# Dealing the maximum chunks otherwise over the groups of heads of a gated cross-attention block

**Profiler page.** How to read it: one execution, slowest core, us unless ns; L and a number is a source line. 1 busy time by engine, 2 the same in 40 slices (tenths; PEclk the granted TensorE clock), 3 DMA queues, 4 the chain that set the end, 5 groups by cost and what they waited for, 6 DMA issues and landing times. The chain is left out here.

```text
span 1018.7 us, 16080 instructions
## 1 busy us (share of the span) xinstructions
PE 871.4 (86%) x4883; PEld 363.1 (36%) x4960; DVE 716.6 (70%) x2488; ACT 565.9 (56%) x1044; POOL 275.1 (27%) x342
## 2 busy tenths in 40 slices
PE   4268489999995898999989999999888998868887
PEld 2125244343232343432324433322222333334556
DVE  1559288778884676878857776888688881369774
ACT  2200255666664556667645566766576767747440
POOL 9317134424100444141014343210000142060100
PEclk9569699999997999999989999999799999979999
DMA  7454932123814321238153110570701400020001
GB/s 244 121 145 86 166 112 75 48 63 91 133 25 97 116 81 48 61 75 143 32 114 115 33 41 7 109 138 2 184 5 50 150 15 12 1 75 1 21 22 42
DMA packets 50751, 78.97 MB, mean 78 GB/s; under 512 B 13245, under 2 KB 40001, under 8 KB 49217
## 3 DMA queue, kind: packets, MB, share of 16 engines
q1 hardware_dynamic: 45480, 67.37, 28.1%
q0 software_dynamic: 2528, 7.25, 2.1%
q10 hardware_dynamic: 2648, 3.20, 1.0%
HBM read 58.04 MB, written 19.55 MB: 76 GB/s over the span
## 5 line engine op out<-in xcount | busy, mean ns | idle before, releaser
L820 DVE CUSTOM_DVE_ANT_0 junk<-ps,bias 128x401 bf16<-128x401 f32 (+1 forms) x1024 | 535.0, 573 | 172.5 <-PE ps L1129 168.6
L782 ACT ACTIVATE probs<-ps 128x512 f32<-128x512 f32 (+1 forms) x832 | 446.2, 601 | 276.0 <-PE ps L1152 214.7
L1129 PE MATMUL ps<-kst,qst 112*128 112x401 bf16 (+1 forms) x1024 | 347.4, 345 | 42.6 <-DMA qst<-qparts_d 16.8
L1152 PE MATMUL ps<-qst,kst 128*128 128x512 bf16 (+1 forms) x759 | 289.9, 387 | 36.1 <-issue 13.5
L1169 PE MATMUL ps<-probs,vals 128*32 128x512 f32 (+1 forms) x1664 | 223.7, 610 | 3.0 <-ACT probs L782 3.0
L1129 PEld LDWEIGHTS ps<-kst,qst 112*128 112x128 bf16 x1024 | 100.5, 98 | 316.0 <-DVE cmax L820 231.8
L1152 PEld LDWEIGHTS ps<-qst,kst 128*128 128x128 bf16 (+1 forms) x832 | 83.5, 101 | 137.4 <-ACT probs L782 62.9
L820 DVE DVE_READ_ACCUMULATOR2_ANT cmax<- 128x1 f32 x1024 | 84.3, 82 | 0.0
L632 POOL TENSOR_SCALAR kp<-kf 128x512 bf16<-128x512 f32 (+1 forms) x31 | 41.2, 1328 | 144.6 <-ACT kf L746 123.4
L643 POOL DMA_DIRECT2D heads_d<-outs x16 | 9.9, 621 | 222.4 <-DVE outs L835 222.4
L1169 PEld LDWEIGHTS ps<-probs,vals 128*32 128x32 f32 (+1 forms) x1664 | 32.9, 108 | 63.5 <-issue 39.6
(11 more groups left out here) (148 smaller groups left out, 646.0 us busy)
## 6 DMA issues: line engine op xcount, KB each, us to landing
kst<-kparts_d SPq DMA_DIRECT2D x30, 400.2 KB
kparts_d<-kp SPq DMA_DIRECT2D x108, 64.0 KB
qst<-qparts_d SPq DMA_DIRECT2D x96, 64.0 KB
kst<-kparts_d SPq DMA_DIRECT2D x30, 200.1 KB
c_s<-in_ctx_dram SPq DMA_DIRECT2D x11, 512.0 KB, 4.1
m_s<-in_mask_BxSxS_ik_dram SPq DMA_DIRECT2D x12, 401.0 KB, 4.6
m_s<-in_mask_BxSxS_ik_dram SPq DMA_DIRECT2D x12, 399.5 KB, 4.7
heads_d<-outs POOLq DMA_DIRECT2D x16, 256.0 KB, 2.5
```

The lines of the kernel that those rows point to most:

```text
L782: nc.scalar.activation(probs[0:r, tile % PR, h, :], ps[0:r, BANK_S + n % RING_S, :], ACT.Exp, scale=SCALE).then_inc(exps, 1)
L820: nc.vector.tensor_tensor_reduce(junk[:, n % RING_C, 0:cn], ps[:, BANK_C + n % RING_C, 0:cn], bias[:, b % 2, qt, c0:c0 + cn], 1.0, LOWEST, ...
L1129: nc.tensor.matmul(ps[:, BANK_C + n % RING_C, 0:cn], qst[g][0:MAX_ROW, h, qt * P:(qt + 1) * P], kst[g][0:MAX_ROW, h, c0:c0 + cn], start=Tr ...
L1152: last = nc.tensor.matmul(ps[0:r, bank, :], kst[g][:, h, kt * P:kt * P + r], qst[g][:, h, :], start=True, stop=not mixed)
```

**Timings so far.**

| | before |
|---|---|
| time, median of 3 | 1023.47 us (1023.32 to 1026.55) |
| profiled execution, its own time | 1020.54 us |
| its span | 1018.7 us |
| TensorE busy | 871.4 us (86%) |
| VectorE busy | 716.6 us (70%) |
| ScalarE busy | 565.9 us (56%) |
| GpSimd busy | 275.1 us (27%) |
| mean granted TensorE clock | 0.939 |

**Reference program.**

```python
x = x + tanh(g_xattn) * xattn(layernorm(x), ctx, ctx, mask, ...)
x = x + tanh(g_ffn) * ffn(layernorm(x), w1, b1, w2, b2)
# xattn:
energy = einsum('bhqd,bhkd->bhqk', Q, K) * scale
energy = where(mask == 0, -1e9, energy)
attn = softmax(energy, axis=-1)
out = einsum('bhqk,bhkd->bhqd', attn, V)
return out.transpose(0, 2, 1, 3).reshape(B, S, HID) @ Wo + bo
```

**Change tried.** Far chunks are no longer 20 in every group: the groups of a batch take 28, 44, 28 and 20 of the group behind the next, and near chunks start where the group before left off. The chunks played in a batch's four groups are thus 72, 80, 48 and 56 in place of 64 each (92 in place of 84 in the very first group, 20 in place of 44 in the last batch's third). They are spread evenly over the 65 slots, where the divisor is now the larger of their number and 44, before of their number and 64. "T" still follows the last near chunk by 7 slots, and so moves with it.

```diff
-EARLY = 20
+FAR = (28, 44, 28, 20)
 LATE = 7
 SLOTS = 5 * KT
...
     gi = b * NG + g
-    first = 0 if gi == 0 else EARLY
+    first = 0 if gi == 0 else FAR[(gi - 1) % NG]
     near = [("C", gi + 1, m) for m in range(first, MC)] if gi + 1 < B * NG else []
-    far = [("C", gi + 2, m) for m in range(EARLY)] if gi + 2 < B * NG else []
+    far = [("C", gi + 2, m) for m in range(FAR[g])] if gi + 2 < B * NG else []
     chunks = near + far
     due = {}
+    spread = max(len(chunks), 44)
     for k, c in enumerate(chunks):
-        due.setdefault(k * SLOTS // max(MC, len(chunks)), []).append(c)
-    t_slot = (len(near) - 1) * SLOTS // max(MC, len(chunks)) + LATE
+        due.setdefault(k * SLOTS // spread, []).append(c)
+    t_slot = (len(near) - 1) * SLOTS // spread + LATE
     t_slot = min(t_slot, SLOTS - 12)
```

**Estimate beforehand.** It took in-order TensorE, waiting in the third group for the next batch's stack, as the main loss: 28 + 21 - 7.5 - 4, about +37 us, of which it took 35, giving 1058 us, range 1038 to 1074.

**After the run.** Change in run time: +5.8%.

| | before | after |
|---|---|---|
| time, median of 4 | 1023.39 us | 1081.27 us (1079.43 to 1086.93) |
| profiled execution, its own time | 1020.54 us | 1081.70 us |
| its span | 1018.7 us | 1079.9 us |
| mean granted TensorE clock | 0.939 | 0.915 |
| TensorE, VectorE, ScalarE busy | 871.4, 716.6, 565.9 us | 890.5, 719.5, 570.1 us |

The ratio is 1.0575, 95% interval 1.0524 to 1.0626: slower by 57.9 us, where +35 was forecast and the range ended at 1074. The work is the same, so the time went mostly into standing still and into a lower clock.

What follows compares the result with a forecast made beforehand.

Steps and rivals of the forecast that it cites:

- The main cause: Third group's first early chunk, at slot 27, waits about 12 us for the next batch's key and query stack.
- The third group's length: Third group of three batches: 48 us instead of 38.5, or +9.5 each, +28 in all.
- The wait: Third group: TensorE reaches the first early chunk after some 14 us, the stack lands after 26.5; about 12 us standing still.
- the rest of the group: Third group outside the wait: about 14 us ahead of it, 20 behind it, 2 more for a fallen clock.
- the clock's term: Third group: 2 us more for a granted TensorE clock that falls after the gap, as in the fourth group (0.93).
- the first group's term: First groups: 8 more chunks beside side work at about 0.22 us each, +1.8, four times.
- The second group's term: Second groups: 16 more chunks at about 0.22 us each, +3.5, four times.
- The gain where chunks are taken off: Fourth groups, 8 chunks fewer: -2.5 three times, -7.5; last batch's third group, 24 fewer: about -4.
- The other side: Stack lands earlier, no stall; moving chunks to groups where VectorE has slack gains about 7 us: 1016 us; over 0.3% faster, chance 0.06.

**Why the prediction was right in direction and short in size.**

**The main cause was foreseen.** The kernel became 57.9 us slower, and the largest part is a wait for a transfer: the third groups of the first three batches took 30.3 us more. The forecast said that the third group's first early chunk would meet the stack of the next batch before it had landed, and TensorE, which works in order, would stand some 12 us in each of three batches. It stood 10.8 to 11.1 us. The cause is the 44 early chunks of the group before: they leave the third group only 20 chunks to play ahead of that one. With all numbers kept and only the third group's early chunks set behind the stack's arrival the kernel took 1059.6 us, 21.7 less. With the 44 put back to 20 and the rest of the change kept it took 1048.0 us, 33.3 less, and the wait fell to 0.3 us. With the 44 alone it took 1073.2 us, 50.2 of the 57.9 us lost. The last two numbers hold the price of the second group's own chunks too: with the 44 alone the four second groups took 25.1 us more than before and the three third groups 24.9.

**The third group's length was nearly right**, +28 forecast and +30.3 measured, but two of its terms missed in opposite directions. The wait was 11 us where 12 were forecast, and the rest of the group 38.4 us where 36 were (14 up to the wait, 20 behind it and 2 for a lower clock). So 48 chunks took hardly less time than the 39.2 us of 64 before. The lower clock was in the sum with 2 us. It was 0.50 in part of the wait, where it costs nothing, and 0.66 in the 6 us behind it, which is about 2 us by that row; so the clock's term held there, and what else kept the group long is not shown. The mean clock of the third group was 0.89, 0.86 and 0.86 in the three batches, before 1.00. The Trainium skill, in "TensorE: Matmul & The Clock Gate", section "HAM oscillation — how this bites in real kernels", describes a kernel in which the wait for the next operand's transfer throttles TensorE again, so that each round of work begins at the low clock. This case's trace agrees: the first 6 us of work behind the wait were at 0.66.

**The step that failed is the first group's term**: "a chunk costs about 0.22 there: +1.8 for 8 more", four times, +7 in all. Measured were +23.7 (5.7 of them ahead of the first output copy, where the same code differed by 3.5 us between two runs). The price of a chunk was not what missed: in the one first group whose clock held (transposition back at slot 50, third batch) 8 chunks cost 2.1 us, 0.26 each. That 0.22 came so near is partly luck, since it was worked out from a first group at a clock of 0.95 against one at 1.00. Two things were missing from the sum:

- The transposition of the maxima moved from slot 50 to slot 45, and there a key block's split stood ahead of the maxima in GpSimd's order. The maxima, ready at 381.94 us, were taken up at 388.11. TensorE waited 2.3 us for them in the second and third batch, VectorE and ScalarE 3, and the clock was 0.87 and 0.85 in the two slices of 6 us around it. With the transposition back at slot 50 alone the clock held there and the kernel took 1071.8 us, 9.5 less; with the other wait gone it took 1052.2 in place of 1059.6, 7.4 less. The change's description says that the transposition moves along; the forecast did not ask what GpSimd does at that time.
- The clock fell in the middle of the first group, to 0.72 in a slice of 6 us, behind a wait for VectorE and, ahead of that, for a mask piece. It did that even with the group's own steps left as before and only the second group's 44 changed (the group 3.3 to 3.4 us longer). Why it held through the same wait before, with TensorE standing 1.4 to 1.8 us at the longest, and fell in nearly all of the later kernels, at 1.9 to 3.9, is not shown: in one group it held at 2.1.

**The second group's term held**: +14 forecast, +16.4 measured. It is about 0.2 to 0.25 us a chunk in the first three batches and 0.39 in the last. **The gain where chunks are taken off was a little too large**: -7.5 forecast for the fourth groups, -5.6 measured, and -4 against -3.4 for the last batch's third.

**The other side** (no stall, and a gain of 7 us from moving chunks from the third group, where VectorE sets the pace, to the first two, where it has slack) was wrong on both counts. Even with the stack's wait and the wait for GpSimd both gone the kernel took 1052.2 and, with the second group at 20, 1042.8 us, still 20 over the kernel before. In the third group before, TensorE was busy 37.66 of 38.50 us, more than VectorE's 33.11, so taking chunks off VectorE could free little. VectorE's slack in the first two groups was no room: TensorE is busy for 52 to 55 of their 55 to 59 us. Added chunks cost time there, yet taking 8 away from the second group gave nothing (54.4 and 55.4 us against 54.9 and 53.9), and why is not shown. Of the last 20 us, by the profiled execution, 12.6 lie in the first groups (4.2 of them ahead of the first output copy), 4.2 in the second and 8.8 in the third, and the fourth gave 5.6 back. How they divide between chunks, clock and spacing was not taken apart further.

**What to carry to other kernels.**

When work is dealt anew between stages, ask of the first item taken early what must have landed for it, and compare two times: when its data arrive, and when the in-order engine now reaches it. Fewer items ahead of it bring it forward while the data stay. Ask the same of each step that rides along with the deal, here the transposition, and look at what the helping engine is doing at its new place; and where one engine is nearly full, slack on another is not room.

**What the runs showed of the hardware.**

- TensorE's clock was 1.00 to the start of an 11 us wait, averaged 0.70 in the first 6 us of it, was 0.50 in the next, 0.66 in the first 6 us of work and then 1.00 again.
- The clock also fell around much shorter standing: with a longest wait of 2.1 us for VectorE it was 0.72 in one 6 us slice of the kernel after, and it stayed at 1.00 all through the same group of another kernel (the transposition back at slot 50) with 2.1 us.
- The same code differs in the stretch up to the first output copy by 3.5 us (189.8 us in the kernel after, 186.2 with only the third group's early chunks moved), so a difference of a few microseconds in one profiled stretch proves nothing.
